# TensorE's extra work spread over the tiles of a residue, and the gap product on its own, four tiles ahead

## The diff under test

Three things. The extra pieces of a residue, which stood at tiles 1, 2, 5 and 7, are dealt out: bins to tile 3, edges to tiles 2 and 4, both edge parts of the weighing to tile 7, a pair's turns to tiles 6 and 7, other pieces to tile 0 or 6; the order of VectorE, GpSimd and SyncE is set to that. The gap product is split from the count product and is issued four tiles ahead (the count product three, as before), and `ee` has four buffers in place of two. The turns that ScalarE evicts (`ht`, `ptt`, `dl`, `h2`) go through the two turning banks in place of the one side bank. The work is the same.

```diff
+ERING = 4
 def unit_order():
-    order = [("count", 0)]
+    order = [("ht", 0, 0), ("ht", 0, 1)] + [("ptt", 0, n) for n in range(4)] + [("count", 0), ("dl", 0, 0), ("dl", 0, 1)]
...
-        if h == 7:
-            order += [("edge", R, 0), ("edge", R, 1)]
+        if h == 2:
+            order.append(("edge", R, 0))
+        if h == 4:
+            order.append(("edge", R, 1))
...
-        ee = sb("ee", [P, 2, 512])
+        ee = sb("ee", [P, ERING, 512])
...
# SyncE, in each residue
+                    if R + 1 < NR:
+                        edges_over(R + 1)
                     if R + 2 < NR:
                         bins_out(R + 2)
-                    if R + 1 < NR:
-                        edges_over(R + 1)
...
# GpSimd, in each residue
+                    ends(R)
...
                     if R + 2 < NR:
                         padded(R + 2)
                         steps(R + 2)
-                    ends(R)
...
# ScalarE
-                if T >= 2:
-                    act.wait_ge(s_dq, T - 1)
-                act.activation(ee[:, T % 2, :], ps_p[T % 2][:, :], ACT.Relu, scale=f27[:, i % 2, r, h:h + 1]).then_inc(s_e, 1)
+                if T >= ERING:
+                    act.wait_ge(s_dq, T - ERING + 1)
+                act.activation(ee[:, T % ERING, :], ps_p[T % 2][:, :], ACT.Relu, scale=f27[:, i % 2, r, h:h + 1]).then_inc(s_e, 1)
...
-                if T + AHEAD < NT:
-                    gap(T + AHEAD)
+                if T + ERING < NT:
+                    gap(T + ERING)
                 tile_evicted(T)
...
# TensorE
+            def params_of(T):
+                return ptt[:, T // TILES % 2, 2 * (T // HEADS % RES) + T % HEADS // QUAD, :]
+
+            def gap_on(T):
+                if T >= 2:
+                    pe.wait_ge(s_e, T - 1)
+                nc.tensor.matmul(ps_p[T % 2][:, :], params_of(T), cp[:, T % QUAD, :], start=True, stop=True).then_inc(s_p, 1)
+
             def tile_on(T):
-                i, r, h = T // TILES, T // HEADS % RES, T % HEADS
-                p = ptt[:, i % 2, 2 * r + h // QUAD, :]
                 if T >= 2:
                     pe.wait_ge(s_dq, T - 1)
-                nc.tensor.matmul(ps_n[T % 2][:, :], p, cn[:, h % QUAD, :], start=True, stop=True).then_inc(s_n, 1)
-                if T >= 2:
-                    pe.wait_ge(s_e, T - 1)
-                nc.tensor.matmul(ps_p[T % 2][:, :], p, cp[:, h % QUAD, :], start=True, stop=True).then_inc(s_p, 1)
+                nc.tensor.matmul(ps_n[T % 2][:, :], params_of(T), cn[:, T % QUAD, :], start=True, stop=True).then_inc(s_n, 1)
...
+                if T + ERING < NT:
+                    gap_on(T + ERING)
                 if T + AHEAD < NT:
                     tile_on(T + AHEAD)
                 turn_tile(T)
                 if h == 0 and R + 1 < NR:
                     counts(R + 1)
-                if h == 1 and R + 2 < NR:
-                    bins(R + 2)
                 if h == 1 and R:
                     weigh(R - 1, 1)
-                if h == 2 and R:
-                    weigh_edges(R - 1, 0)
-                    weigh_edges(R - 1, 1)
+                if h == 2:
+                    turn_edges(R, 0)
+                if h == 3 and R + 2 < NR:
+                    bins(R + 2)
+                if h == 4:
+                    turn_edges(R, 1)
                 if h == 5:
                     weigh(R, 0)
+                if h == 7:
+                    weigh_edges(R, 0)
+                    weigh_edges(R, 1)
...
-                if h == 7:
-                    turn_edges(R, 0)
-                    turn_edges(R, 1)
...
# VectorE
-                if h == 3 and R + 2 < NR:
-                    binned(R + 2)
-                if h == 5 and R + 1 < NR:
-                    edge_terms(R + 1)
+                if h == 2 and R + 1 < NR:
+                    edge_terms(R + 1)
+                if h == 5 and R + 2 < NR:
+                    binned(R + 2)
```

## The computation

```python
freq = MIN_FREQ + jax.nn.sigmoid(wave[..., 0]) * (MAX_FREQ - MIN_FREQ)     # 8 heads a token
phase = jnp.tanh(wave[..., 1]) * freq
offs = phase[..., None] + freq[..., None] * taps                           # 32 taps
pos = jnp.clip(jnp.arange(Lx)[None, :, None, None] + offs, 0.0, Lx - 1)
i0 = jnp.floor(pos).astype(jnp.int32); frac = pos - jnp.floor(pos)
gathered = g0 + frac[..., None] * (g1 - g0)                                # rows i0 and i0 + 1 of x
kmat = (x @ kernel_w.T + kernel_b).reshape(Bx, Lx, H, K)                   # 64 bins a head
bins = jnp.clip(jnp.floor((offs + MAX_RECEPTIVE) / (2.0 * MAX_RECEPTIVE) * K), 0, K - 1)
w = jnp.take_along_axis(kmat, bins, axis=3)
y = jnp.einsum('blhs,blhsd->blhd', w, gathered).reshape(Bx, Lx, Cx) @ out_w.T
```

## The kernel as it stood

| | before |
|---|---|
| median of 3 runs | 1491.42 us (1490.12 to 1495.94) |
| profiled execution, time | 1488.08 us |
| profiled execution, span | 1486.3 us |
| PE busy | 1196.9 us (81%) |
| DVE busy | 1049.9 us (71%) |
| ACT busy | 924.4 us (62%) |
| POOL busy | 718.3 us (48%) |

### Its profile

The page is one execution under the profiler, slowest core; times in us unless marked ns, Lnnn a source line. Parts: engine busy times, 40 slices in busy tenths (PEclk is TensorE's granted clock), DMA queues, the critical chain, the costliest instruction groups (busy, mean ns, idle before and its releaser), DMA issues.

```text
span 1486.3 us, 35019 instructions
## 1 busy us (share of the span) xinstructions
PE 1196.9 (81%) x11339; PEld 769.4 (52%) x11339; DVE 1049.9 (71%) x2314; ACT 924.4 (62%) x1905; POOL 718.3 (48%) x930
## 2 busy tenths in 40 slices
PE   0589988898899898898989988898992399999950
PEld 0346655555565555555555555555652155565530
DVE  1388798888978887888888798878884233333336
ACT  0277777777677777777677777777770155555530
POOL 4253146348536644753573476255243645455430
PEclk9999999999999999999999999999996699999985
DMA  5345434544443454445445444544351253222227
GB/s 160 112 127 139 119 100 135 151 108 136 129 136 106 130 145 116 125 133 136 114 127 149 115 108 121 148 115 115 109 148 56 70 160 95 73 73 69 73 90 281
DMA packets 208737, 180.22 MB, mean 121 GB/s; under 512 B 147633, under 2 KB 177201, under 8 KB 208177
## 3 DMA queue, kind: packets, MB, share of 16 engines
q1 hardware_dynamic: 199888, 160.07, 38.4%
q0 software_dynamic: 8672, 17.92, 3.6%
HBM read 95.81 MB, written 82.12 MB: 120 GB/s over the span
## 4 chain that ended last, share of the span: by engine, by line
PE 47%; DVE 18%; issue 14%; ACT 9%; POOL 7%; DMA 4%; SPq 1%; DVEq 0%; ACTq 0%; POOLq 0%
DVE aw L1301 9%; PE ps L995 8%; PE ps L1138 7%; PE ps L1015 6%; PE ps L984 4%; ACT att L779 4%; PE ps L1153 3%; PE ps L987 3%; DVE dq L1291 3%; PE ps L952 3%; POOL slot_scratch L570 2%; ACT ee L771 2%; PE ps L1002 2%; PE ps L1145 2%; DMA att<-y_scratch 1%
## 5 line engine op out<-in xcount | busy, mean ns | idle before, releaser
L771 ACT ACTIVATE ee<-ps,f 128x512 f32<-128x512 f32 x512 | 354.7, 693 | 202.9 <-PE ps L987 200.6
L1291 DVE SCALAR_TENSOR_TENSOR dq<-ps,ee 128x512 int32<-128x512 f32 x512 | 352.7, 689 | 135.7 <-ACT ee L771 83.5
L1301 DVE TENSOR_TENSOR aw<-dq,ks 128x520 f32<-128x520 int32 x512 | 415.3, 811 | 1.2 <-DMA ks<-k_scratch 1.2
L995 PE MATMUL ps<-ident,aw 128*128 128x128 f32 x2048 | 323.2, 281 | 49.7 <-DVE aw L1301 30.6
L995 PEld LDWEIGHTS ps<-ident,aw 128*128 128x128 f32 x2048 | 237.6, 142 | 221.0 <-DVE aw L1301 132.1
L779 ACT ACTIVATE att<-ps 128x512 f32<-128x512 f32 x512 | 308.1, 602 | 21.2 <-PE ps L995 20.8
L984 PE MATMUL ps<-cn,ptt 128*128 128x512 bf16 x512 | 199.9, 390 | 38.9 <-DVE dq L1291 38.1
L601 POOL COPY kn<-kn 128x256 f32<-128x256 f32 x64 | 25.4, 397 | 390.9 <-DVE kn L1281 390.9
L987 PE MATMUL ps<-cp,ptt 128*128 128x512 bf16 x512 | 196.7, 384 | 0.0
L701 POOL DMA_INDIRECT y_scratch<-aw,idu x135 | 129.2, 957 | 129.3 <-ACT aw L875 128.1
L570 POOL DMA_INDIRECT slot_scratch<-hrow,spotu x128 | 133.6, 1044 | 81.2 <-DVE aw L1301 47.5
(11 more groups left out here) (175 smaller groups left out, 1689.8 us busy)
## 6 DMA issues: line engine op xcount, KB each, us to landing
k_scratch<-kn SPq DMA_DIRECT2D x64, 512.0 KB, 2.6
ka<-e_scratch SPq DMA_DIRECT2D x64, 512.0 KB, 3.9
ks<-k_scratch SPq DMA_DIRECT2D x128, 130.0 KB, 4.3
e_scratch<-kr SPq DMA_DIRECT2D x128, 126.0 KB, 3.5
dl<-slot_scratch SPq DMA_DIRECT2D x135, 65.0 KB, 1.8
att<-y_scratch SPq DMA_DIRECT2D x16, 512.0 KB, 5.1
xc<-in_x SPq DMA_DIRECT2D x8, 512.0 KB, 5.9
h_scratch<-hx SPq DMA_DIRECT2D x8, 512.0 KB, 5.1
```

Source lines behind the costliest of these rows:

```text
L771: act.activation(ee[:, T % 2, :], ps_p[T % 2][:, :], ACT.Relu, scale=f27[:, i % 2, r, h:h + 1]).then_inc(s_e, 1)
L995: last = nc.tensor.transpose(bank[:, j * P:j * P + P], aw[:, T % RING, o:o + P], ident[:, :])
L1291: nc.vector.scalar_tensor_tensor(dq[:, T % 2, o:o + 512], ps_n[T % 2][:, :], SCALE, ee[:, T % 2, :], ALU.mult, ALU.add).then_inc(s_dq, 1)
L1301: nc.vector.tensor_tensor(aw[:, T % RING, :].rearrange("p (g k) -> p g k", k=8), dq[:, T % 2, :].rearrange("p (g k) -> p g k", k=8), rows( ...
```

## Expected

No engine was full; a wait loop of tap count, gap and products paced the tiles. Of 77.2 us idle 45 return, of 25.4 some 5: 1491 - 50 = 1441 us, between 1408 and 1482 us.

## Timing with the edit

The kernel now needs 2.7% less time.

The changed kernel took 1452.4 us (median of 4 runs, 1450.69 to 1455.38), the kernel before 1492.66 us beside it: ratio 0.9731, 95% interval 0.9705 to 0.9758, 40 us faster. The forecast was 1441 us with a range of 1408 to 1482 us.

The account below looks back on a forecast made before the run.

Parts of the forecast that it names:

- The tiles are paced by a loop: Main loop, 2.04 us a tile: tap count waits for gap, gap for its product, queued behind a count product awaiting VectorE.
- VectorE the busiest: Main loop: VectorE busiest of the two that matter, 127 to 129 us of every 150; TensorE, 132 to 134, close behind.
- the gap product's freed place: TensorE's queue: gap product leaves the wait for the tap count, starts one tile earlier; slack grows from two tiles to three-plus.
- the spread lumps: TensorE's queue: 1.02 us of bins and 1.08 us of weighing, formerly in one row with gap products 3.37 us apart, are spread.
- 45 us of the 77.2 come back: VectorE's 77.2 us idle for the gap: 45 us return, the rest reappears as count product waits or VectorE's own queue.
- some 5 of the 25.4: VectorE's 25.4 us idle for the count product: some 5 us return.
- Nothing is added to any engine: All engines: the same products, evictions and VectorE steps are done, so 0 us of work is added.
- The way to the other side: Edges turned in third tile wait for GpSimd, stalling TensorE 1.5 us in each of 64 residues: about 1535 us; slower 0.12.
- four to five: Edges in each residue: turned four to five tiles sooner, in what the forecast read as slack.
- The tail isn't touched: End of the kernel, behind 1150 us: the change leaves it as it was.

## Afterwards

### Why the prediction was right, and where its sum was not

- **Direction and size.** 1441 us was forecast, 1452.4 us measured, inside the range; 50 us of gain were expected and 40 us came. The main cause of the gain is that VectorE no longer waits ahead of its tap count (its first step for each tile) for ScalarE's gap and TensorE's count product: 102.6 us before, 32.1 us after. The main reason why it is not more is a new stall at ScalarE's second norm, told of below, which took 31 us back. That the time came within 11 us of the forecast is in part luck: the gain of the parts was put 20 us too low, and the stall was not in the sum.
- **"The tiles are paced by a loop" of gap, tap count and products.** Right in the main: with both parts in place and the stall taken away, the tap count waits 1.7 us and the kernel takes 1421.25 us, 70 us less than before. But not all of the idle time came back as time. VectorE then waits 22.8 us for the wave products (not at all before) and 13.9 us for the output products (1.5 us before), and the change puts the wave products and one of the two output products of a pair one tile ahead of their use, where they were two tiles ahead; that this is why they are waited for is read from the order of the queues, no run moved them. The forecast also called VectorE the busiest, where its own rows have TensorE higher (132 to 134 us of 150, with modelled ends, against 127 to 129); these shares do not say which of the two paces the loop.
- **The credit.** The forecast gave the gain to the gap product's freed place first and to the spread lumps second. Both take away the same wait, so that the shares depend on the order in which they are counted, but with the stall away dealing out is the larger in either order: first, it brings 60 us (1432.05 us), and the gap product 11 us more; second, it brings 31 us on top of the 39 us of the gap product (1452.33 us). With dealing out alone and no stall, VectorE's wait for the gap fell from 70.5 to 23.2 us; with the gap product alone, to 0.5 us, while that for the count product rose from 22.9 to 35.7 us. Dealing out was tried together with the order and the banks that go with it; the banks made 4 us with both parts in place (1425.46 us without them).
- **"45 us of the 77.2 come back" and "some 5 of the 25.4".** Both terms were too small: the waits fell by 53 and 17.5 us, and without the stall to 0.3 and 1.4 us. The gain that the two parts can bring is 70 us, not 50.
- **What the sum left out: "Nothing is added to any engine".** No work was added, but a wait was. ScalarE's second norm needs a tile, `shift`, that GpSimd makes; before, it came 0.35 us ahead of its use. Dealing out gives GpSimd the bins 3.6 us later in the residue before (9.0 against 5.4 us from its start) and makes this residue 3.8 us shorter (14.7 against 18.5 us), so that ScalarE stood some 6.1 us, in each of 6 pairs, and TensorE and VectorE behind it. Moving this norm from tiles 1 and 3 to tiles 5 and 7 brought 1452.4 to 1421.25 us, and the third residue of a pair from 22.8 to 16.6 us: 31 us that the stall had taken.
- **The way to the other side.** GpSimd's being late for a queue in order was named, but at the turned edges, with 1.5 us in each of 64 residues. TensorE waited there for 10.4 us in the whole loop, in 17 places; the stall of this kind stood at another entry, one that the change moved by one tile only. The edges are turned five and three tiles sooner, not four to five.
- **"The tail isn't touched."** Right: from the last evicted count to the end it was 396.3 us before and 394.6 us after. The start, of which the forecast said nothing, got 3.6 us shorter (ScalarE's first count at 60.8 and not at 64.4 us), by the turning banks: with the side bank in their place it was 64.3 us.

### What to carry to other kernels

When a loop over engines with queues in order is made faster, list the waits that were just met before the change (a releaser that ended less than a tile ahead of its use): they are the first candidates for new stalls, and they stand where the diff may not look. A table of iteration lengths by position in the period shows such a stall at once, where busy shares hide it (VectorE was busy 128 to 130 us of every 150 before and after) and the list of waits has it among thirty others. And two parts that each remove the same wait don't add up; to divide the credit, take the new stall away first, then undo one part at a time, and give both orders.

### What the runs showed of the hardware

- VectorE's two kinds of products behave differently beside GpSimd. The multiplication into `aw` (two inputs from SBUF) has a median of 691 ns and goes to 3100 ns after the change; the tap count (one input from PSUM, one from SBUF) never passed 695 ns in 512, and one that ran wholly beside GpSimd's copy of the grid (at 575.58 us, with this copy moved) took 0.69 us. Here is a long multiplication of the kernel before, beside GpSimd's differences of the steps:

```profile
644.18 2.79 DVE L1301 TENSOR_TENSOR aw<-dq,ks 128x520 f32<-128x520 int32 x1
```

```profile
643.75 2.67 POOL L593 TENSOR_TENSOR dt<-ht 128x896 f32<-128x896 f32 x1 [0.87 <-ACT ht L714]
```

  It ended 0.55 us after GpSimd's operation, not much less than its own 0.69 us. The Trainium skill, page "SBUF — State Buffer", section "Summary: rules for kernel authors", says that an operation of VectorE with two SBUF inputs and one of GpSimd that reads SBUF exclude each other, the second waiting until the first is done. These rows agree: the multiplication started second and waited. After the change the longest ones, 3.10 us, stand beside the copy of the grid, which here ran from 574.75 to 576.77 us:

```profile
574.23 3.10 DVE L1290 TENSOR_TENSOR aw<-dq,ks 128x520 f32<-128x520 int32 x1
```

```profile
573.24 1.09 POOL L573 DMA_INDIRECT slot_scratch<-hrow,spotu  x1 [0.30 <-issue]
574.36 0.27 POOL L617 TENSOR_SCALAR ka<-kn 128x8 f32<-128x8 f32 x1
574.57 0.26 POOL L618 TENSOR_SCALAR ka<-kn 128x8 f32<-128x8 f32 x1
574.75 2.02 POOL L625 COPY hg<-hgr 128x1024 f32<-128x1024 f32 x2
```

  Here too the multiplication ended 0.56 us after the copy, but by its record it started 0.52 us ahead of it, and still it waited, in six pairs. GpSimd had been at work without a pause of more than 0.03 us since before it started; which of these operations held it first, no run shows.
- Taking such a collision off VectorE did not pay here: with the copy moved, VectorE's multiplications took 17 us less in the loop, but the copy took 2.96 us and not 2.02 us, what stood behind it on GpSimd came later, and the time stayed (1423.54 against 1421.25 us).
- TensorE's granted clock fell behind the stall. Four stretches of the third residue (order as in the windows above, the clock is the third figure from the end):

```profile
613.00:616.00 3.00, 0.00 (x0) 0.00 (x0) 1.17 (x2) 0.27 (x1) 2.21 (x7) 1.00 0.41 78
...
618.50:621.00 2.50, 2.42 (x6) 1.40 (x7) 0.84 (x2) 2.29 (x6) 0.00 (x0) 0.50 0.10 38
621.00:624.00 3.00, 3.00 (x14) 2.15 (x13) 1.99 (x3) 2.51 (x6) 1.83 (x3) 0.60 0.09 35
624.00:627.00 3.00, 3.00 (x48) 2.38 (x47) 2.67 (x4) 2.46 (x5) 2.92 (x3) 1.00 0.81 314
```

  TensorE did nothing from 612.99 to 618.58 us; right behind, the clock was 0.50, the lower of its two levels (1.2 of 2.4 GHz), and from 624 us on it was back at 1.00. The mean over the residue's 23 us was 0.85. In the kernel before, this residue ran at 1.00, but the second one of the same pair at 0.91 (0.67 from 620 to 623 us, behind 3 us in which TensorE was busy for 1.87 us), so that there was a dip in a pair before the change too.
